# One kernel of four layers: projected rows z stored with the channels inside the columns, and the q, k, v tile kept from attention for the projection with Wo

## The diff under test

The scratch tensor z is laid out (batch, column, channel, 768) instead of (batch, channel, column, 768), so that the source of a conv window is one contiguous run of 384 KB; the store of a block of z then writes rows of 3 KB that are 24 KB apart. In the attention of batch 1, the result of a group is written by GpSimd into Q where that group's k was, and is not stored to HBM. In the same block, once q of the last group has been read, the attended values of batch 0 are loaded into Q where q was, and once v of the last but one group has been turned, Wo, the channel mix's matrix (now built on the host), the constants and the first two residual blocks are loaded into Q where v was. `project_mix` reads all of them from Q; its block keeps only the residual loads from n = 2 on.

```diff
-                        zz = zd.rearrange("b c w j f -> (b c) w (j f)")
                         sp.wait_ge(set_up, 1)
-                        for lo, hi in ((0, CW_HALO), (CW_HALO + W, ZROWS)):
-                            sp.dma_start(zz[:, lo:hi], zero[:, :].rearrange("p (o f) -> p o f", o=1).broadcast_to([B * C, hi - lo, 3 * H])).then_inc(pad_out, 16)
+                        for b0 in range(B):
+                            for lo, hi in ((0, CW_HALO), (CW_HALO + W, ZROWS)):
+                                sp.dma_start(zd[b0, lo:hi].rearrange("w c j f -> c w (j f)"),
+                                             zero[:, :].rearrange("p (o f) -> p o f", o=1).broadcast_to([C, hi - lo, 3 * H])).then_inc(pad_out, 16)
...
-                    dst = zd[b, c:c + 1, CW_HALO + q * P:CW_HALO + (q + 1) * P]
-                    sp.dma_start(dst.rearrange("o w j f -> (o w) (j f)"), z[:, n % SZ].rearrange("p j f -> p (j f)")).then_inc(z_out[n % SZ], 16)
+                    dst = zd[b, CW_HALO + q * P:CW_HALO + (q + 1) * P, c]
+                    sp.dma_start(dst.rearrange("w j f -> w (j f)"), z[:, n % SZ].rearrange("p j f -> p (j f)")).then_inc(z_out[n % SZ], 16)
...
-                    src = zd[b, :, bass.ds(w0, CW_IN)].rearrange("c w j f -> w c (j f)")
+                    src = zd[b, bass.ds(w0, CW_IN)].rearrange("w c j f -> (w c) (j f)")
                     sp.dma_start(Zc[:, p, u].rearrange("p j f -> p (j f)"), src).then_inc(z_in[p], 16)
...
+    kept_in = b == B - 1
+    planes_in, mix_in = g_.sem("planes_in"), g_.sem("mix_in")
...
-                store(g)
-            for k in range(2):
-                sp.wait_ge(o_out[k], NG // 2 * 16)
+                if not kept_in:
+                    store(g)
+            if kept_in:
+                sp.wait_ge(roped, NG - 1)
+                for c in range(C):
+                    dst = Q[:, 0].rearrange("p (h c) w -> p h c w", h=FH)[:, :, c, 0:W]
+                    sp.dma_start(dst, ad[0, c].rearrange("(h p) w -> p h w", p=P)).then_inc(planes_in, 16)
+                sp.wait_ge(filled, turn["values", NG - 2] + 1)
+                for dst, src in ahead_of_mix:
+                    sp.dma_start(dst, src).then_inc(mix_in, 16)
+                sp.wait_ge(planes_in, 16 * C)
+                sp.wait_ge(mix_in, 16 * len(ahead_of_mix))
+            else:
+                for k in range(2):
+                    sp.wait_ge(o_out[k], NG // 2 * 16)
...
-                nc.gpsimd.tensor_tensor(osb[:, g % 2], osb[:, g % 2], rsb[:, g % 2], ALU.mult).then_inc(divided, 1)
+                dst = plane(1, g) if kept_in else osb[:, g % 2]
+                nc.gpsimd.tensor_tensor(dst, osb[:, g % 2], rsb[:, g % 2], ALU.mult).then_inc(divided, 1)
...
-                if g >= 2:
+                if g >= 2 and kept_in:
+                    act.wait_ge(divided, g - 1)
+                elif g >= 2:
                     act.wait_ge(o_out[g % 2], g // 2 * 16)
                 nc.scalar.copy(osb[:, g % 2], ps_o[:, :]).then_inc(o_copied, 1)
...
+class MixTiles:
...
+    def __init__(self, Q, x, io, tab):
+        flat = Q[:, 2].rearrange("p a w -> p (a w)")
+        at = np.cumsum([0, NQ * C * FH * RQ, 2 * 2 * RQ * CQ, NQ * 2, 2, B * GROUPS, 2 * 2 * W]).tolist()
+        wt, wk, bias, cb, own, r = (flat[:, lo:hi] for lo, hi in zip(at, at[1:]))
+        self.wt = wt.rearrange("p (q c k f) -> p q c k f", q=NQ, c=C, k=FH)
+        self.wk, self.cb, self.own = wk, cb, own
+        self.bias = bias.rearrange("p (q k) -> p q k", k=2)
+        self.r = r.rearrange("p (n k w) -> p n k w", n=2, k=2)
+        self.loads = [(wt, io["L0_conv_Wo"]), (wk, io["mix_taps"]), (bias, io["L0_conv_bo"]), (cb, io["L0_conv_o_conv_b"]), (own, tab["half_group"])]
+        for n in range(2):
+            for half in range(2):
+                self.loads.append((self.r[:, n, half], mix_rows(x, n, half)))
+
...
+def project_mix(nc, ctx, x, Q, tiles, x1, t_out):
...
-    wt = g.sb("wt", [P, NQ, C, FH, RQ])
-    O = g.sb("o", [P, B, C, FH, W])
-    bias = g.sb("bias", [P, NQ, 2])
-    cb = g.sb("cb", [P, 2])
-    same = g.sb("same", [P, RQ])
-    wr = g.sb("wr", [P, 2, C])
-    wk = g.sb("wk", [P, 2, 2, RQ, CQ])
+    wt, bias, cb, own, r = tiles.wt, tiles.bias, tiles.cb, tiles.own, tiles.r
...
     with nc.Block() as block:
         @block.sync
         def _(sp):
-            def load_weights(q):
-                sp.dma_start(wt[:, q].rearrange("p c k f -> p (c k f)"), wo[:, q].rearrange("p c k f -> p (c k f)")).then_inc(w_in, 16)
-
-            def load_residual(n):
-                if n >= 2:
-                    sp.wait_ge(summed, 2 * (n - 1))
+            for n in range(2, NN):
+                sp.wait_ge(summed, 2 * (n - 1))
                 for half in range(2):
-                    sp.dma_start(r[:, n % 2, half], rows(x, n, half)).then_inc(r_in[n % 2], 16)
-
-            def load_values(b, half):
-                for c in range(half * CQ, (half + 1) * CQ):
-                    sp.dma_start(O[:, b, c], ad[b, c].rearrange("(h p) w -> p h w", p=P)).then_inc(o_in[b][half], 16)
-
-            load_weights(0)
-            load_values(0, 0)
-            sp.dma_start(bias[:, :, :].rearrange("p q k -> p (q k)"), bo).then_inc(c_in, 16)
-            for k in range(2):
-                sp.dma_start(wr[:, k], ocw[k * CQ:(k + 1) * CQ].unsqueeze(1).broadcast_to([CQ, RQ, C])).then_inc(c_in, 16)
-                sp.dma_start(cb[:, k:k + 1], ocb[k * CQ:(k + 1) * CQ].unsqueeze(0).broadcast_to([RQ, CQ, 1])).then_inc(c_in, 16)
-            sp.dma_start(same[:, :], tab["same_rows"]).then_inc(c_in, 16)
-            sp.dma_start(own[:, :], tab["half_group"]).then_inc(c_in, 16)
-            load_values(0, 1)
-            load_residual(0)
-            for q in range(1, NQ):
-                load_weights(q)
-                if q == 1:
-                    load_residual(1)
-            for half in range(2):
-                load_values(1, half)
-            for n in range(2, NN):
-                load_residual(n)
+                    sp.dma_start(r[:, n % 2, half], mix_rows(x, n, half)).then_inc(r_in[n % 2], 16)
 
         @block.tensor
         def _(pe):
             def project(n):
                 b, q = n // NQ, n % NQ
-                if n < NQ:
-                    pe.wait_ge(w_in, 16 if n == 0 else 16 * NQ)
                 if n >= 2:
                     pe.wait_ge(m_high, n - 1)
...
-                    if q == 0:
-                        pe.wait_ge(o_in[b][half], 16 * CQ)
                     for k in range(FH):
                         for c in range(CQ):
-                            ins = nc.tensor.matmul(pm[c * RQ:(c + 1) * RQ, n % 2, half], wt[:, q, half * CQ + c, k], O[:, b, half * CQ + c, k],
+                            ins = nc.tensor.matmul(pm[c * RQ:(c + 1) * RQ, n % 2, half], wt[:, q, half * CQ + c, k], Q[:, b, k * C + half * CQ + c, 0:W],
                                                    start=(k == 0), stop=(k == FH - 1))
...
-            act.wait_ge(c_in, 16 * 7)
...
         def _(dve):
-            dve.wait_ge(c_in, 16 * 7)
-            for k in range(2):
-                nc.vector.tensor_tensor(wk[:, k].rearrange("p o f c -> p o (f c)").rearrange("p o (f c) -> p o f c", c=CQ),
-                                        same[:, :].rearrange("p (u f v) -> p u f v", u=1, v=1).broadcast_to([P, 2, RQ, CQ]),
-                                        wr[:, k].rearrange("p (o u c) -> p o u c", o=2, u=1).broadcast_to([P, 2, RQ, CQ]), ALU.mult).then_inc(built, 1)
-            dve.wait_ge(built, 2)
             flat = [a.rearrange("p k o f -> p (k o f)") for a in (wkp[0][:, :, :, :], wkp[1][:, :, :, :])]
-            whole = wk[:, :, :, :, :].rearrange("p k o f c -> p (k o f c)")
+            whole = tiles.wk
             nc.vector.tensor_copy(flat[0], whole).then_inc(mix_set, 1)
             dve.wait_ge(mix_set, 1)
             nc.vector.tensor_tensor(flat[1], whole, flat[0].bitcast(F32), ALU.subtract).then_inc(mix_set, 1)
...
-                dve.wait_ge(r_in[n % 2], (n // 2 + 1) * 16 * 2)
                 if n >= 2:
+                    dve.wait_ge(r_in[n % 2], n // 2 * 16 * 2)
                     dve.wait_ge(y_out[n % 2], n // 2 * 16 * 2)
...
-    zd = dram("z_scratch", (B, C, ZROWS, 3, H))
+    zd = dram("z_scratch", (B, ZROWS, C, 3, H))
...
             Q = ga.sb("q", [P, 3, FH * C, QW])
+            tiles = MixTiles(Q, io["x"], io, tab)
             for b in range(B):
                 with ExitStack() as c2:
                     conv_qkv(nc, c2, b, zd, T, cb, Q)
                 with ExitStack() as c2:
-                    attention(nc, c2, b, Q, rope, ad, eye)
-        t1 = g.stat_tiles("1")
-        with ExitStack() as c2:
-            project_mix(nc, c2, io["x"], ad, io["L0_conv_Wo"], io["L0_conv_bo"], io["L0_conv_o_conv_w"], io["L0_conv_o_conv_b"], x1, tab, t1)
+                    attention(nc, c2, b, Q, rope, ad, eye, tiles.loads)
+            with ExitStack() as c2:
```

(59 more changed lines are left out.)

## The program it belongs to

```python
def _mcl(x, Wm, b):                       # one 256x256 matrix per channel
    return jnp.einsum('bcgw,cfg->bcfw', x, Wm) + b[None, :, :, None]
def _conv(x, w, b, pad):                  # 1 x 7 (q, k, v) or 1 x 1 (o) over columns, mixes channels
    y = jax.lax.conv_general_dilated(x, w, (1, 1), [(0, 0), (pad, pad)], dimension_numbers=('NCHW', 'OIHW', 'NCHW'))
    return y + b[None, :, None, None]

q = _rope(split_heads(_conv(_mcl(x, Wq, bq), q_conv_w, q_conv_b, 3)))
k = _rope(split_heads(_conv(_mcl(x, Wk, bk), k_conv_w, k_conv_b, 3)))
v = split_heads(_conv(_mcl(x, Wv, bv), v_conv_w, v_conv_b, 3))
a = softmax(einsum('bceqd,bcekd->bceqk', q, k) / sqrt(h))
o = einsum('bceqk,bcekd->bceqd', a, v)    # back to (b, c, h, w)
return _conv(_mcl(o, Wo, bo), o_conv_w, o_conv_b, 0)
```

## Baseline

| | |
|---|---|
| time, median of 3 runs | 2437.96 us (2436.08 to 2443.09) |
| the profiled execution's own time | 2440.51 us |
| its span | 2438.7 us |
| mean granted TensorE clock | 0.941 |
| TensorE busy (matmul) | 2147.6 us (88%) |
| VectorE, ScalarE, GpSimd busy | 1401.5, 984.1, 1032.1 us |
| conv loads `cv_z<-z_scratch` | 104 issues of 384 KB, 7.7 us each from issue to landing (median) |
| conv matmuls (line 573) | 1248, first at 191.7 us, last at 710.5 us |
| project_mix projections (line 997) | 512, first at 1069.0 us, last at 1183.5 us |

### Its profile

One profiled execution on the slowest core, in us unless ns is written; L12 is line 12 of the kernel. 1 busy time (PEld: TensorE's weight loads), 2 busy tenths in 40 slices (PEclk: granted clock), 3 DMA queues, 4 the chain that ended last, 5 costly groups with the idle time before them and its releaser, 6 DMA issues. The chain is left out here.

```text
span 2438.7 us, 36116 instructions
## 1 busy us (share of the span) xinstructions
PE 2147.6 (88%) x13392; PEld 1456.9 (60%) x13392; DVE 1401.5 (57%) x2092; ACT 984.1 (40%) x1813; POOL 1032.1 (42%) x692
## 2 busy tenths in 40 slices
PE   4997699999778999959699989999999957995998
PEld 3787544444664444414377877877877845663676
DVE  6443567775355777614334435435445458995995
ACT  2320045555003555523344535535445425533451
POOL 3420346773014776413122323313323328863983
PEclk9998789999887999979799999999999978997999
DMA  8649501110760111054534244244343247736782
GB/s 323 217 189 232 142 23 40 53 40 19 191 175 29 43 40 40 27 199 160 186 110 158 87 143 143 87 143 140 106 143 111 84 121 219 215 93 160 206 230 68
DMA packets 138252, 313.16 MB, mean 128 GB/s; under 512 B 17162, under 2 KB 28298, under 8 KB 129898
## 3 DMA queue, kind: packets, MB, share of 16 engines
q1 hardware_dynamic: 119914, 277.41, 36.6%
q10 hardware_dynamic: 18176, 33.56, 3.9%
HBM read 226.34 MB, written 71.99 MB: 122 GB/s over the span
## 5 line engine op out<-in xcount | busy, mean ns | idle before, releaser
L878 DVE TENSOR_REDUCE at_nm<-at_ps_a 128x1 f32<-128x512 f32 x512 | 326.1, 678 | 178.6 <-PE at_ps_a L732 178.6
L1280 DVE TENSOR_TENSOR ml_f_low<-ml_f,ml_f_high 128x512 fp32r<-128x512 f32 x128 | 177.3, 1385 | 389.9 <-ACT ml_f_high L1255 389.9
L1329 POOL TENSOR_TENSOR ml_ht_low<-ml_hf,ml_ht_high 128x512 fp32r<-128x512 f32 x128 | 166.1, 1298 | 544.6 <-ACT ml_hf L1252 544.6
L822 ACT ACTIVATE at_pt<-at_ps_c 128x512 f32<-128x512 f32 x512 | 278.0, 595 | 231.3 <-PE at_ps_c L749 231.3
L1251 ACT ACTIVATE ml_ht_high<-ml_ps_h,ml_b1t 128x512 fp32r<-128x512 f32 x128 | 88.2, 689 | 378.0 <-PE ml_ps_h L1190 330.6
L1201 PE MATMUL ml_ps_o<-ml_f_high,ml_ht_high 128*128 128x512 f32 x512 | 201.4, 393 | 21.7 <-DVE ml_f_low L1280 11.9
L1190 PE MATMUL ml_ps_h<-ml_xt_high,ml_f_high 128*128 128x512 f32 x512 | 205.0, 400 | 10.4 <-issue 7.0
L1190 PE MATMUL ml_ps_h<-ml_xt_high,ml_f_low 128*128 128x512 f32 x512 | 201.7, 394 | 0.0
L1190 PE MATMUL ml_ps_h<-ml_xt_low,ml_f_high 128*128 128x512 f32 x512 | 201.6, 394 | 0.0
L1201 PE MATMUL ml_ps_o<-ml_f_high,ml_ht_low 128*128 128x512 f32 x512 | 199.9, 390 | 0.0
L1201 PE MATMUL ml_ps_o<-ml_f_low,ml_ht_high 128*128 128x512 f32 x512 | 199.7, 390 | 0.0
(11 more groups left out here) (225 smaller groups left out, 5332.1 us busy)
## 6 DMA issues: line engine op xcount, KB each, us to landing
ml_f<-in_L_conv_fc_weight SPq DMA_DIRECT2D x64, 1024.0 KB, 4.9
cv_z<-z_scratch SPq DMA_DIRECT2D x104, 384.0 KB, 7.7
z_scratch<-pj_z SPq DMA_DIRECT2D x64, 384.0 KB, 2.4
at_ts<-at_q SPq DMA_DIRECT2D x64, 256.0 KB, 2.4
sa_xw<-x SPq DMA_DIRECT2D x36, 256.0 KB, 4.3
sb_xw<-x SPq DMA_DIRECT2D x36, 256.0 KB, 4.8
pj_x<-in_x SPq DMA_DIRECT2D x8, 1024.0 KB, 12.3
attended<-at_osb SPq DMA_DIRECT2D x32, 256.0 KB, 2.0
```

Source lines behind the costliest of these rows:

```text
L822: nc.scalar.activation(pt[:, t, h], ps_c[:, e % RING], ACT.Exp).then_inc(emptied, 1)
L878: nc.vector.tensor_reduce(nm[:, g % 2, t, h:h + 1], ps_a[:, e % RING], AX_X, ALU.max, negate=True).then_inc(maxed, 1)
L1280: nc.vector.tensor_tensor(f2p[1][:, s % 2], f2[:, s // CH % 2, s % CH], f2p[0][:, s % 2].bitcast(F32), ALU.subtract).then_inc(f2_low, 1)
L1329: nc.gpsimd.tensor_tensor(hT[1][:, s % 2], hf[:, s % 2], hT[0][:, s % 2].bitcast(F32), ALU.subtract).then_inc(h_low, 1)
```

## Measured

Run time went down by 1.5%.

The kernel after takes 2400.55 us (median of 4 runs, 2398.22 to 2405.81) against 2437.18 us before beside it: a ratio of 0.985 with a 95% interval of 0.982 to 0.987, so 37 us are gained. The forecast was 2410 us between 2399 and 2422. The profiled execution of after has a span of 2400.3 us, that of before 2438.7 us.

A forecast was written before the change was run, and what follows sets the result against it. The prediction took saturated DMA engines to bound the conv stages, TensorE close behind, and the attention to project_mix seam to lie all on the path: 2438 - 22 - 7 + 1 = 2410 us, between 2399 and 2422.

The forecast's parts named there:

- the seam: From attention's last division to project_mix's first mix: with everything in Q, the mix starts at about 1071 us, not 1092.8; 22 us gained.
- the conv stages: Both conv stages: saturated DMA engines relieved, TensorE close behind; ceiling about 13 us, 7 us counted as gained.
- loads moved into attention: In attention, beside a stage bound by TensorE and VectorE: the moved loads cost it an estimated 1 us.
- the contiguous source: Conv loads: strided source served at about two thirds of the engines' rate elsewhere; one contiguous run expected to relieve it.
- slower case: Contiguous windows or z stores served worse: 15% lower bandwidth costs conv stages 13 us each, front 5; 2449 us; slower 0.03.

## Looking back

### Why the time fell by 37 us, and where the forecast of 2410 us was right and wrong

The main cause of the gain is the seam between attention and project_mix: from the last division of attention to the first channel mix it takes 11.0 us in place of 36.2, which is 25.3 of the 38.4 us between the two profiled spans. The second cause is the two conv stages, 19.2 us, with the wait for their first loads some 3 us shorter. A front that ends later takes part of it back. The forecast summed 22 us from the seam, 7 us from the conv stages, and 1 us lost to loads moved into attention, and gave 2410 us. The kernel took 2400.5 us, in the range of 2399 to 2422 but 10 us under its middle.

**The seam: right, a little small.** The forecast was that TensorE starts to project as soon as the last division is over, since everything it needs is already in Q, and that the first mix comes 22 us sooner. It comes 25.3 us sooner. With the tile kept and its loads moved, but z laid out as before, the kernel took 2419.4 us (ratio 0.991, 0.9885 to 0.9936), and the seam took 10.9 us. The 3 us over the forecast are a start 0.8 us after the division, where 1.5 was assumed, and the pace of the projections: 64 instructions in 8.6 us, where 6.4 us for each 32 was taken from the rows of before. There TensorE had stood for 6.9 us and then 4.1 us between projections and the granted clock was 0.50 to 0.56; after, it projects without a break and the granted clock is 0.50 from 1044 to 1046 us and 1.00 from 1048. A wait of 1.5 us for GpSimd's low part ahead of the mix, which the forecast left out, takes some of it back.

**Moved loads: right.** The stretch from the first attention matmul of batch 1 to the last division is 334.4 us before and 334.3 after. With the new layout of z alone, and so without the moved loads, it is 334.2. The loads cost it nothing measurable, against 1 us assumed.

**The conv stages: the limit right, the size wrong.** The forecast said that the loads saturate the DMA engines, and they did: the engines' share fell from 1.04 to 0.89, and TensorE no longer waited for a load in mid stage. It then took as ceiling for both stages 13 us, twice the 6.7 us for which the trace of batch 0 names TensorE as waiting in mid stage, with TensorE busy for 72.6 of 85 us "close behind", and counted 7 us. The stages gained 11.6 and 7.6 us, 19.2 together, more than that ceiling. The step that failed is the reading of waits and busy time as the room that is left. The named waits are only a part of it: in batch 1 they were 2.9 us, and in both stages 9.6 us, half of the gain. The other half, 8.9 us, had been counted as TensorE's busy time: the same 624 matmuls are busy for 77.30 us before and 72.25 after in batch 0, for 76.83 and 72.95 in batch 1.

A conv matmul's record lasts 275 ns, but at full clock and unhindered one starts each 110 ns, so a delay of up to 165 ns between two of them leaves no idle time in the profile. In the same 20 us of the conv stage TensorE was busy 17.98 us before and 20.00 after, but started 148 and 182 matmuls. The 2.0 us of idle time stand for 34 matmuls at 110 ns, 3.7 us. Both numbers could be read before: 148 matmuls in 20 us is 135 ns each, and the last 48 of the stage, which wait for nothing, start 113 ns apart. The Trainium skill, in "Perfetto Trace Analysis", section "Identifying the Most-Contended Engine", says that matmul busy time is not a good measure of how close TensorE is to its peak, because its instructions are pipelined. By that rule the 72.6 of 85 us was no bound, and the trace agrees: 11% more busy time held 23% more matmuls.

**Why the loads became faster: not for the reason given.** The forecast laid it to the contiguous source. Two runs say otherwise. With one unused row behind each column, so that the eight rows of a column lie together but the source of a load is 16 by 8 by 768, the loads were as slow as before: 540 ns to issue, 8.1 us to landing, a DMA share of 1.04 at 251 GB/s, and the kernel took 2425.4 us. With every row followed by 3 KB of nothing, so that no two rows touch but the source is 128 rows at one stride, they were as fast as after: 333 ns, 3.6 us, 0.88 at 301 GB/s, and 2402.7 us. So of the four layouts the two whose source two dims describe are fast and the two that need three are slow, wherever the rows lie. The same rows at the same addresses, read in both forms, were not tried. In 40 us of the conv stage of batch 0 the queue's packets take 104.4% of 16 engines for 3588 packets before, and 86.8% for 4267 after, which is 186 ns (1.044 x 16 x 40 us / 3588) and 130 ns each; the number of packets in the kernel with the new layout alone is exactly that of before, 138252, and so are the bytes. So the same packets are served faster. What inside the DMA path makes the difference stays open. No run here shows which engine moves which rows. The Trainium skill, in "DMA: Bandwidth & Descriptors", section "The descriptor swizzle", gives a split of a 128-partition transfer in which each engine writes through one port of SBUF; that 16 by 8 sources are split otherwise and pay for it would fit, but was not tried.

**The front: missed.** The forecast put no cost on it, save in its slower case, where it blamed the z stores with rows 24 KB apart. The first conv matmul starts 7.5 us later, and the first conv load is issued 9.0 us later (194.7 us in place of 185.7); from that issue TensorE waits 4.5 us in place of 6.0. The cause is the zero pads, which are written to z in mid front: before, two DMAs from 16 partitions; after, four from 8. They hold SyncE's queue for 7.4 us in place of 2.1 and while they are under way the DMA share is 0.47 at 49 GB/s, where before it was 0.96 at 121, so that the z stores behind them are late. VectorE waits 12.0 us for its buffer and TensorE 7.8 us, and then runs at a granted clock of 0.50 from 117 to 120 us. With the pads written from 88 and 24 partitions, one row from each, and all else as after, the first conv matmul started at 191.5 us in place of 199.2 and the kernel took 2393.6 us (ratio 0.981, 0.9789 to 0.9827). The stores with rows 24 KB apart were in that kernel too. It issued its first conv load at 187.1 us, 1.4 us later than before, and the kernel with the kept tile alone, whose front is that of before, at 186.8; so those stores cost 1.4 us at most, and nothing that can be told from the spread. The Trainium skill states, in "DMA: Bandwidth & Descriptors", section "Why a DMA increments its semaphore by 16 and not by 1", that a DMA is spread over the largest number of engines, 16 at most, that divides the outermost dim of both sides. By that rule an outermost dim of 8 means 8 engines, and the trace agrees: 0.47 of 16.

The two misses had opposite signs: some 15 us too little for the conv stages with their first loads, 9 us missed in the front. With 4 us too little for the seam and the moved loads together this makes the 10 us between forecast and measurement. That the time fell inside the range is in part luck: with most of the front's loss taken away, the kernel took 2393.6 us, below the range.

### What to carry to other kernels

In a stage of short pipelined matmuls, take the headroom from the start-to-start pace at full clock against the pace where nothing hinders, not from idle time or named waits, which here showed half of it. When a layout changes, look at what every DMA that touches the tensor becomes: whether the source of the load needs two dims or three (19 us in two stages here, whether contiguous or not), and from how many partitions, and in what form, a small fill is written (7.7 us here). A fill that shares a queue with stores on the path can hold those stores up: here TensorE stood for 7.8 us behind one.

### What the runs showed of the hardware that was not expected

- A 384 KB load into 128 partitions, 3 KB each, issued from SyncE: with a source of 16 by 8 rows 540 ns to issue, 7.7 to 8.1 us to landing and a DMA share of 1.04 at 238 to 252 GB/s; with a source of 128 rows 333 ns, 3.6 to 3.8 us, and a share of 0.84 to 0.91 at 289 to 301 GB/s, with rows touching or 3 KB apart alike. In the second form TensorE was busy throughout, so the loads may have room left.
- Where rows lie in HBM made no difference: channels 1.6 MB or 3 KB apart were about equally slow in the three-dim form.
- Zero fills of 11 or 3 rows of 3 KB from each partition: while those from 16 partitions were under way the DMA share was 0.96 at 121 GB/s, and while those from 8 were, 0.47 at 49 GB/s; the latter held the issuing queue for 7.4 us. Even 121 GB/s at a share near 1 is half of what the slow conv loads moved. The same bytes from 88 and 24 partitions, one row from each, held the queue for 3.3 us.
